# Second graph layer of a four-part graph network: roots of the last keys and queries apart, copies on VectorE, another order of scores and propagations

**Profiler page.** One profiled execution on the slowest core, in us unless ns is written; L12 is line 12 of the kernel. 1 busy time (PEld: TensorE's weight loads), 2 busy tenths in 40 slices (PEclk: granted clock), 3 DMA queues, 4 the chain that ended last, 5 costly groups with the idle time before them and its releaser, 6 DMA issues.

```text
span 156.8 us, 2672 instructions
## 1 busy us (share of the span) xinstructions
PE 146.3 (93%) x854; PEld 109.4 (70%) x854; DVE 116.3 (74%) x335; ACT 96.2 (61%) x190; POOL 85.3 (54%) x119
## 2 busy tenths in 40 slices
PE   7798899899999999998999979879999999999991
PEld 2256576456786678686878849657888888888890
DVE  3779799666763279399959670855999899998973
ACT  3267668355789957079424368318894966966900
POOL 8879999979997999897736060310000033123030
PEclk9999999999999999999999999999999999999999
DMA  5996649997002973000000000000000000000002
GB/s 173 349 279 154 154 116 306 335 234 279 6 0 67 324 203 149 0 0 2 4 0 0 0 0 4 0 0 0 0 2 6 0 0 0 0 0 4 0 0 67
DMA packets 6925, 12.61 MB, mean 80 GB/s; under 512 B 1088, under 2 KB 1984, under 8 KB 6848
## 3 DMA queue, kind: packets, MB, share of 16 engines
q1 hardware_dynamic: 6224, 11.86, 24.8%
q0 software_dynamic: 288, 0.30, 0.9%
q10 hardware_dynamic: 400, 0.30, 0.7%
HBM read 10.22 MB, written 0.26 MB: 67 GB/s over the span
## 4 chain that ended last, share of the span: by engine, by line
PE 63%; POOL 11%; DVE 11%; ACT 5%; issue 4%; DMA 4%; POOLq 1%; DVEq 0%; ACTq 0%
PE ps L1245 59%; POOL w_lo L451 2%; DMA q_st<-h_lo 2%; POOL w_lo L452 2%; POOL w_hi L448 2%; DMA x_sb<-in_x 2%; DVE xn L856 2%; POOL root L440 2%; DVE stats L837 2%; POOL k_st L451 1%; ACT big L791 1%; PE ps L1311 1%; ACT part L607 1%; POOL k_st L452 1%; DVE w_hi L1151 1%
## 5 line engine op out<-in xcount | busy, mean ns | idle before, releaser
L468 POOL TENSOR_TENSOR o_sb<-o_sb,part 128x512 f32<-128x512 f32 x5 | 6.9, 1385 | 40.3 <-DVE part L1192 34.2
L888 DVE CUSTOM_DVE_ANT_0 ps<-ps,mask 128x512 f32<-128x512 f32 x32 | 22.0, 704 | 5.6 <-PE ps L1245 5.4
L791 ACT ACTIVATE big<-ps,early_sb 128x512 f32<-128x512 f32 x32 | 20.8, 685 | 8.3 <-PE ps L1245 8.3
L586 ACT ACTIVATE big<-ps 128x1024 f32<-128x1024 f32 x16 | 16.4, 1027 | 6.0 <-PE ps L1245 5.7
L1245 PE MATMUL ps<-q_st,k_st 128*128 128x256 f32 x64 | 18.3, 374 | 0.0
L1245 PE MATMUL ps<-maskT,identb 128*128 128x512 bf16 (+3 forms) x42 | 15.0, 357 | 0.4 <-ACT big L728 0.4
L1245 PE MATMUL ps<-k_st,q_st 96*128 96x512 f32 x32 | 13.9, 455 | 1.2 <-DVE mx L888 0.9
L1245 PE MATMUL ps<-w_hi,h_hi 128*128 128x512 f32 (+1 forms) x36 | 14.1, 392 | 0.0
L1151 DVE TENSOR_TENSOR h_lo<-big,h_hi 128x512 fp32r<-128x512 f32 x16 | 12.6, 810 | 1.3 <-ACT h_hi L799 1.0
L1245 PE MATMUL ps<-w_lo,h_hi 128*128 128x512 f32 (+1 forms) x36 | 13.3, 368 | 0.0
L1245 PEld LDWEIGHTS ps<-q_st,k_st 128*128 128x128 f32 x64 | 12.5, 195 | 0.9
(11 more groups left out here) (258 smaller groups left out, 400.3 us busy)
## 6 DMA issues: line engine op xcount, KB each, us to landing
w_raw<-in_chunks SPq DMA_DIRECT2D x12, 256.0 KB, 7.5
adj_sb<-in_adj SPq DMA_DIRECT2D x4, 256.0 KB, 3.9
k_raw<-in_chunks SPq DMA_DIRECT2D x4, 256.0 KB, 3.1
big<-in_chunks SPq DMA_DIRECT2D x4, 256.0 KB, 3.4
late_sb<-in_late SPq DMA_DIRECT2D x1, 988.5 KB, 7.4
sel<-late_sb SPq DMA_DIRECT2D x1, 512.0 KB, 10.5
q_raw<-in_chunks SPq DMA_DIRECT2D x2, 256.0 KB, 5.0
early_sb<-in_early SPq DMA_DIRECT2D x1, 387.0 KB, 3.2
```

Source lines behind the costliest of these rows:

```text
L468: nc.gpsimd.tensor_tensor(acc[:, :], acc[:, :], part[:, e % 2, :], ALU.add).then_inc(S["acc_made"], 1)
L586: nc.scalar.activation(big[:, 2 * h:2 * h + 2, :], ps[:, b:b + 2, :], ACT.Exp, scale=DH ** -0.5)\
L791: nc.scalar.activation(whole[:, c, :], ps[:, (c + 1) % 4, :], ACT.Gelu, bias=e_("fb1", i, E * KT)).then_inc(S["h_act"], 1)
L888: nc.vector.tensor_tensor_reduce(out=ps[:, n % 2, :], in0=ps[:, n % 2, :], in1=mask[:, t, :], scale=1.0, scalar=-3e38, op0=ALU.add, op1=AL ...
```

**Old kernel.**

- median of 3 runs: 158.91 us (158.38 to 161.72)
- the profiled execution: 158.62 us, span 156.8 us
- TensorE busy (PE): 146.3 us, 93% of the span
- VectorE busy (DVE): 116.3 us, 74%
- ScalarE busy (ACT): 96.2 us, 61%
- GpSimd busy (POOL): 85.3 us, 54%
- granted TensorE clock: 1.0 of full speed in the mean

**Computes.**

```python
def _L1_gnn_ref(features, adj, Wq, Wk):
    Qn = _cos_normalize(features @ Wq.T)      # x / max(norm(x), 1e-4)
    Kn = _cos_normalize(features @ Wk.T)
    raw_att = Kn @ Qn.T
    att = softmax(where(adj > 0, raw_att, NEG), axis=1)
    prop_fea = att @ features
    adj_mask = (sum(adj, axis=1) > 0)[:, None]
    prop_fea = adj_mask * prop_fea + (1.0 - adj_mask) * features
    return 0.5 * prop_fea + 0.5 * features

x = x + _L1_gnn_ref(_layernorm(x), adj, Wq, Wk)
```

**Patch.**

- The second piece of scores goes to bank 6 (it was in bank 2), and the transposed queries of the last tile to bank 7.
- The squared lengths of the last tile's keys and queries are announced apart, and bounded and raised to -1/2 apart, keys first.
- VectorE instead of ScalarE copies the keys of tiles 2 and 3 and the queries of tile 3.
- VectorE takes the statistics of tile 2 before the sums of tile 3, and scales the rows of tiles 0 and 1 ahead of the last two sums; `kept` is spread between the copies.
- TensorE takes `propagate_pair(0)` before the last keys and queries, `propagate_pair(1)` before the scores of tile 2's keys, `propagate_pair(2)` before the last two scores; pieces 3 and 4 are scored, and exponentiated, ahead of piece 2.

```diff
@@ -93,7 +93,8 @@
 LAST_BANK = 3
 KQ_BANK = [5, 4]
 PV2_BANK = [0, 0, 1, 6]
-ATTEND = [(0, 2, 0, 2), (1, 2, 0, 2), (2, 5, 0, 3), (0, 3, 2, 3), (1, 3, 2, 3), (3, 7, 0, 3),
+ATTENDED = [0, 1, 3, 4, 2, 5, 6, 7, 8, 9]
+ATTEND = [(0, 2, 0, 2), (1, 6, 0, 2), (2, 5, 0, 3), (0, 3, 2, 3), (1, 3, 2, 3), (3, 7, 0, 3),
           (0, 2, 3, 4), (1, 3, 3, 4), (2, 5, 3, 4), (3, 4, 3, 4)]
@@ -286,8 +287,6 @@
         def attended_cols(i):
             j, bank, a, b = ATTEND[i]
-            if bank == 2 and i < 2:
-                return slice(2 * P * i, 2 * P * (i + 1))
             if bank == 3 and i in (3, 4):
                 return slice((i - 3) * P, (i - 2) * P)
             return slice(0, (b - a) * P)
@@ -454,9 +453,15 @@
             def norms(t):
-                pool.wait_ge(S["kq_max"], t + 1)
-                nc.gpsimd.tensor_tensor(rs[:, t, :], rs[:, t, :], minus_half[:, 0:2], ALU.pow)\
-                    .then_inc(S["kq_root"], 1)
+                if t < T - 1:
+                    pool.wait_ge(S["kq_max"], t + 1)
+                    nc.gpsimd.tensor_tensor(rs[:, t, :], rs[:, t, :], minus_half[:, 0:2], ALU.pow)\
+                        .then_inc(S["kq_root"], 1)
+                    return
+                for i in range(2):
+                    pool.wait_ge(S["kq_max"], t + i + 1)
+                    nc.gpsimd.tensor_tensor(rs[:, t, i:i + 1], rs[:, t, i:i + 1], minus_half[:, 0:1], ALU.pow)\
+                        .then_inc(S["kq_root"], 1)
             def add_part(e):
@@ -712,7 +717,8 @@
                 for i in range(2):
                     last = nc.scalar.activation(squares[:, 2 * t + i, :], ps[:, bank, i * D:(i + 1) * D], ACT.Square,
                                                 accum_out=ss[:, t, i:i + 1])
-                last.then_inc(S["kq_ss"], 1)
+                    if i or t == T - 1:
+                        last.then_inc(S["kq_ss"], 1)
             def queries_copy(t):
                 act.wait_ge(S["kq_mm"], t + 1)
@@ -730,8 +736,8 @@
             def attend(i):
                 j, bank, a, b = ATTEND[i]
-                act.wait_ge(S["at2_mm"], {0: 2, 3: 5}.get(i, i + 1))
-                act.wait_ge(S["kq_root"], j + 1)
+                act.wait_ge(S["at2_mm"], {3: 4}.get(i, ATTENDED.index(i) + 1))
+                act.wait_ge(S["kq_root"], T + 1 if j == T - 1 else j + 1)
                 nc.scalar.activation(prob2[:, j, a * P:b * P], ps[:, bank, attended_cols(i)], ACT.Exp,
                                      scale=rs[:, j, 1:2]).then_inc(S["exp2"], 1)
@@ -755,13 +761,9 @@
             attend(1)
             keys_normed(2)
             lengths(3)
-            keys_copy(2)
-            queries_copy(3)
+            attend(3)
             keys_normed(3)
-            attend(2)
-            attend(3)
-            keys_copy(3)
-            for i in range(4, len(ATTEND)):
+            for i in ATTENDED[3:]:
                 attend(i)
             act.wait_ge(S["warmed"], 3)
             nc.scalar.activation(warm[:, :], warm[:, :], ACT.Gelu).then_inc(S["warmed"], 1)
@@ -1041,6 +1043,8 @@
                 dve.wait_ge(S["gm2"], 2 * t + half + 1)
                 for i in range(EH):
                     if t == T - 1 and half and i == EH // 2:
+                        rows_normed(0)
+                        rows_normed(1)
                         dve.wait_ge(S["gm2"], 2 * T + 1)
                     ins = add_expert(t, half, i)
                     if i < EH - 1:
@@ -1048,17 +1052,22 @@
                 ins.then_inc(S["combined"], 1)
                 dve.wait_ge(S["combined"], 2 * t + half + 1)
-            def bound(t):
+            def bound(t, some=slice(0, 2)):
                 dve.wait_ge(S["power_in"], POWER_NO[f"f{t}"] + 1)
-                dve.wait_ge(S["kq_ss"], t + 1)
+                dve.wait_ge(S["kq_ss"], t + 1 + some.start)
                 a = POWER[f"f{t}"][0]
-                nc.vector.scalar_tensor_tensor(out=rs[:, t, :], in0=base[:, a:a + 1].to_broadcast([P, 2]),
-                                               scalar=COS_EPS ** 2, in1=ss[:, t, :], op0=ALU.mult, op1=ALU.max)\
-                    .then_inc(S["kq_max"], 1)
+                nc.vector.scalar_tensor_tensor(
+                    out=rs[:, t, some], in0=base[:, a:a + 1].to_broadcast([P, some.stop - some.start]),
+                    scalar=COS_EPS ** 2, in1=ss[:, t, some], op0=ALU.mult, op1=ALU.max).then_inc(S["kq_max"], 1)
+            def last_queries_copy():
+                dve.wait_ge(S["kq_mm"], T + 1)
+                nc.vector.tensor_copy(kqT[:, 1, tok(T - 1)], ps[:, 7, 0:P]).then_inc(S["q_copied"], 1)
+            def late_keys_copy(t):
+                dve.wait_ge(S["kq_tr"], t + 1)
+                nc.vector.tensor_copy(kqT[:, 0, tok(t)], ps[:, 6, 0:P]).then_inc(S["kq_copied"], 1)
             def rows_normed(t):
                 scaled(x2, f_sb, [t], f"f{t}", S["fr"])
@@ -1094,18 +1103,22 @@
             combine(2, 0)
             bound(1)
             combine(2, 1)
+            rows_statistics(2)
             combine(3, 0)
             combine(3, 1)
-            rows_statistics(2)
             bound(2)
             rows_statistics(3)
-            rows_normed(0)
-            rows_normed(1)
-            bound(3)
+            kept(0)
+            late_keys_copy(2)
+            last_queries_copy()
+            bound(3, slice(0, 1))
             rows_normed(2)
+            bound(3, slice(1, 2))
+            kept(1)
             rows_normed(3)
-            for t in range(T):
-                kept(t)
+            late_keys_copy(3)
+            kept(2)
+            kept(3)
             def last_rows(i, tiles, bank, name):
@@ -1565,8 +1578,12 @@
                 else:
                     pe.wait_ge(S["kq_normed"], t - 1)
                     pe.wait_ge(S["q_copied"], t - 1)
-                mm(ps[:, bank, 0:2 * D], xT[:, tok(t)], l_("wkq"))
-                mm(ps[:, bank, 2 * D:3 * D], l_("wkq")[:, D:2 * D], xT[:, tok(t)]).then_inc(S["kq_mm"], 1)
+                rows = mm(ps[:, bank, 0:2 * D], xT[:, tok(t)], l_("wkq"))
+                turned = ps[:, bank, 2 * D:3 * D]
+                if t == T - 1:
+                    rows.then_inc(S["kq_mm"], 1)
+                    turned = ps[:, 7, 0:D]
+                mm(turned, l_("wkq")[:, D:2 * D], xT[:, tok(t)]).then_inc(S["kq_mm"], 1)
             def keys_back(t):
                 pe.wait_ge(S["kq_normed"], t + 1)
@@ -1574,6 +1591,8 @@
                     pe.wait_ge(S["h0_act"], KT + 1)
                 else:
                     pe.wait_ge(S["kq_copied"], t)
+                    if t == 2:
+                        pe.wait_ge(S["exp2"], 2)
                 nc.tensor.transpose(ps[:, 6, 0:P], kqn[:, t, :], ident).then_inc(S["kq_tr"], 1)
             def logits(hf):
@@ -1629,34 +1648,33 @@
             attention(0)
             attention(1)
             features_back(3)
-            keys_queries(3)
             def propagate_pair(j):
-                pe.wait_ge(S["exp2"], [1, 2, 3, 6][j])
+                pe.wait_ge(S["exp2"], [1, 2, 5, 6][j])
                 pe.wait_ge(S["fr"], j + 1)
                 for t in (0, 1):
                     last = propagate(t, j)
                 return last
             propagate_pair(0)
+            keys_queries(3)
             keys_back(2)
+            propagate_pair(1)
             pe.wait_ge(S["kq_copied"], 3)
-            attention(2)
-            pe.wait_ge(S["combined"], 2 * T)
-            pe.wait_ge(S["exp2"], 2)
             attention(3)
             attention(4)
+            attention(2)
             keys_back(3)
-            pe.wait_ge(S["f_copied"], T)
             pe.wait_ge(S["q_copied"], T)
             attention(5)
-            propagate_pair(1)
             pe.wait_ge(S["kq_copied"], T)
-            for i in range(6, len(ATTEND)):
-                pe.wait_ge(S["exp2"], [2, 5, 3, 3][i - 6])
-                attention(i)
+            attention(6)
+            pe.wait_ge(S["exp2"], 4)
+            attention(7)
             propagate_pair(2)
+            attention(8)
+            attention(9)
             propagate_pair(3).then_inc(S["pv2"], 1)
             for j in range(T):
                 last = propagate(2, j)
```

**Effect.** Faster: a run takes 0.84% less time than it did.

The changed kernel takes 157.52 us (median of 8 runs) against 158.76 us for the kernel before in the same runs; the ratio is 0.9916, 95% interval 0.9889 to 0.9944, or 1.33 us of 158.76. The ratio compares only executions in the faster of two states, while the medians also hold three that were some 2% slower. The profiled execution's span is 155.3 us, after 156.8 us.

A forecast was written before the change was run, and what follows sets the result against it. TensorE's own order of work was taken as the bound: 0.96 us idle, less 0.2 and 0.1, about 0.7 us earlier at the handover. From 158.91 us, with runs down to 158.38 us, it predicted 158.0 us, range 157.3 to 158.8.

The forecast's parts named there:

- side effects: Taken off the 0.96 us: last keys and queries starting about 0.2 us later, last normalised keys awaited perhaps 0.1 us.
- A fear that did not come true: On VectorE, the bound before the root waits behind two new copies; the last keys' later wait costs perhaps 0.1 us.
- VectorE's gap ahead of the last sums: 1.24 us on VectorE before the last two expert sums, filled by two row scalings (0.60 us) and tile 2's statistics (0.65 us).

**Why the prediction held, and what was mis-sized in it.**

TensorE stood still twice in the kernel before: 0.60 us for the transposed features of the last tile (the first wait) and 0.36 us for the copied keys of tile 2 (the second wait). The prediction said that two propagation pairs (some 0.5 us of TensorE each) fill these waits, that 0.96 us of idle time less 0.3 us for side effects, about 0.7 us, is gained where VectorE takes over the propagated tiles, and that the end gains what this handover gains. It gave 158.0 us, in 157.3 to 158.8 us; measured was 157.52 us against 158.76 us.

The direction and the mechanism held. The stretch from the start of the last feature transposition on TensorE to the handover (VectorE's first reciprocal) went from 8.26 us to 7.01 us, so it gave 1.25 us instead of 0.7 us, and what follows it stayed as long as it was (58.47 us before, 58.45 us now). That the time fell into the range is owed to the range's width of 1.5 us rather than to the sum: 158.91 us, the time known then, less 0.7 us is 158.2 us.

**The main cause is the new order on TensorE.** With only the two pairs put back where they were, the changed kernel lost 0.88 us of the 1.25 us and took 158.26 us (0.9960 of the kernel before, where the whole change has 0.9916). But the order works only with its operands ready: the two pairs and the early scaling of rows 0 and 1 alone, on the kernel before, gave 0.46 us, and the rest of the change without the moved pairs 0.37 us. With everything else as changed, late scaling of those rows costs 0.89 us of the stretch, a first exponential that waits for two pieces of scores 0.53 us, and late statistics of tile 2 0.65 us. These overlap, and do not add up.

**The step that failed is the size of the first wait.** The prediction priced it at 0.60 us of idle time less 0.2 us, because the first pair needs the first exponential, which it took to end only just before the features are copied. From the transposition to the point where TensorE turns the keys of tile 2 (the end of what the first wait can touch) it took 2.36 us before and 1.39 us after, so the first wait gave 0.97 us instead of 0.4 us. Of this, 0.52 us is the pair taken out from between, and 0.14 us comes because the last keys and queries start sooner behind the transposition (0.74 us instead of 0.88 us) and not later. The other 0.31 us is that from their start to the next start on TensorE it is 0.65 us instead of 0.96 us. Two things were overlooked.

First, the second piece of scores went to another PSUM bank, and with it went the wait of the first exponential for that piece. The exponential starts ahead of the transposition (89.84 us), where it came behind it (90.07 us) in the kernel before. ScalarE's row before, and after:

```profile
90.27 0.47 ACT L735 ACTIVATE big<-ps,rs 128x256 f32<-128x256 f32 x1 [1.03 <-PE ps L1245]
```

```profile
89.50 0.47 ACT L741 ACTIVATE big<-ps,rs 128x256 f32<-128x256 f32 x1 [0.49 <-PE ps L1258]
```

With the wait alone put back, the stretch is 0.53 us longer. The Trainium skill, page "PSUM — Partial Sum Buffer", section "PSUM bank collisions raise a hardware error", says that software must keep two engines off one bank (and its quadrant of partitions) at the same time; that would make the old wait a need of the shared bank. No run here was made to put two engines on one bank at once; the traces show only what the wait cost.

Second, the pair behind the keys and queries had waited for its scaled rows, a wait for which no TensorE row gives an idle time. In the kernel before VectorE began the scaling at 91.43 us, and the pair started at 91.91 us. With the rows early and the pairs in their old places, keys and queries took 0.76 us to the pair's start instead of 0.96 us, so 0.20 us of the 0.31 us was this wait. The other 0.11 us came with the stop itself: the first two matmuls after it are listed with 0.70 us, and with 0.59 us when they follow others closely.

**The second wait was sized right.** Forecast were 0.36 us less 0.1 us, the latter for a wait for the last keys. From the turned keys of tile 2 to the handover it took 5.90 us before and 5.62 us after, a gain of 0.28 us. The wait for the last keys shows too: the two 128x384 matmuls ahead of their turn and the turn itself hold TensorE for 0.88 us (92.73 to 93.61 us), where the same work took 0.65 us and 0.11 us before.

**A fear that did not come true.** VectorE's copies were to hold back the bound of the last keys, so that these come about when they did. ScalarE began to scale the last keys 3.19 us after the transposition (93.03 us, less 89.84 us) instead of 3.64 us (93.71 us, less 90.07 us), and by then the exponential ahead of them on ScalarE set their time:

```profile
92.77 0.37 ACT L741 ACTIVATE big<-ps,rs 128x128 f32<-128x128 f32 x1 [0.93 <-PE ps L1258]
93.03 0.36 ACT L729 ACTIVATE big<-ps,rs 128x128 f32<-128x128 f32 x1
```

The split root and the copies on VectorE, which the title puts first, are together worth 0.15 us of the stretch: with both put back the kernel took 157.81 us. Which of the two gives the 0.15 us was not tried apart; the trace of that run shows the scores waiting for copied keys, which speaks for the copies.

The new order of the scores was not undone by itself. It acts behind the turned keys, and with the two pairs put back and this order kept, that part took 6.06 us, where it was 5.90 us before: without the pairs the order gains nothing there. Whether the moved pairs need it stays open.

VectorE's gap ahead of the last sums was called just full, and it was: the two scalings and the sums follow each other with no idle time in the row, and the sums were not late.

The Trainium skill, page "Perfetto Trace Analysis", section "Optimization Strategy", advises to find the gaps on the contended engine, to see which semaphores it waits for, and to make those dependencies start sooner. The traces agree: 1.25 us came with TensorE's busy time unchanged (146.3 and 146.4 us), and each of three dependencies made late again cost 0.53 to 0.89 us of the stretch.

**What to carry to other kernels.**

Work moved into a wait is worth the wait only if all its own operands are ready by then: list every semaphore it needs and when each is met, on all engines, before pricing the idle time, and count a moved buffer or bank as a possible wait removed. Price a wait from start to start of the work on both sides rather than by the idle time in the row, which leaves out the slower restart and waits that show as no idle time. In an order with several conditions, undo them one at a time on the changed kernel; the effects can overlap, and a part tried alone on the old kernel can show less than it is worth (here 0.46 us, where undoing it cost 0.88 us).

**What was not expected of the hardware.**

The power of -1/2 (the root) of the last tile, taken apart, costs GpSimd more in all and its first column comes little sooner: 0.74 us for the two columns together in the kernel before, and 1.11 us for the two taken singly in the changed one. That is an estimate of 0.55 us for the first, 0.19 us sooner, and the second comes 0.37 us later:

```profile
92.18 1.11 POOL L463 TENSOR_TENSOR rs<-rs,minus_half 128x1 f32<-128x1 f32 x2 [0.49 <-DVE rs L1060]
```
